# Four chained layers on eight cores: layer 0 in plain fp32 by row and column halves, values projected into the heads' layout, and new instruction orders

### Which function is being tuned?

```
# layer 0: cross attention over the transposed sample: 64 channels, 256 positions, 8 heads of 64
xn = norm over the 64 channels and 256 positions of x, times gamma, plus beta
q, k, v = Wq @ xn + bq, Wkv @ ctx + bkv          # q, k, v: 512 x 256
P = softmax(q_h.T @ k_h / 8)                     # 256 x 256 for each of 8 heads
x = x + Wo @ concat_h(v_h @ P.T) + bo
# layer 1: RWKV block
xa = ln(x); sx = shift(xa, state from ctx) - xa
five mixes xa + sx * (maa + m) -> w, k, v, r, g   # m through tanh and two small matmuls
s = w * s + k (x) v over 64 steps, 32 heads of 8 x 8;  y = r . (faaaa * k (x) v + s)
x = x + (groupnorm(y) * silu(g)) @ Wo.T
x = x + sigmoid(xr2 @ fWr.T) * (relu(xk2 @ fWk.T) ** 2 @ fWv.T)
# layer 2: self attention, cross attention (16 heads of 16, masks), MLP with gelu (256 -> 1024 -> 256)
scores = scores * mask - 10000 * (1 - mask);  probs = softmax(scores)
u = h @ w1 + b1;  x = x + gelu_tanh(u) @ w2 + b2
# layer 3: one-head cross attention, x + alpha * softmax(q k.T / 16) v w_o.T
```

### What does the change do?

All five instruction streams are written anew.

- Layer 0 uses plain fp32. Samples come in pairs, one in partitions 0 to 63 and one in 64 to 127. A product is two matmuls of 64 rows, one in each row half, that write different banks. Scores are taken for two heads of a sample at once (from each row half one). The values of the two samples of a pair go into the two column halves of one bank, which leaves no sum of halves behind them. The splits into high and low parts, the low part of the queries and the transfer that reads x a second time are gone. Half of the query and value copies are on VectorE.
- Main: the values of the 16-head attentions are projected straight into the layout that the heads read (values_by_parity), with no swap by DMA and no rearranging copies; their bias is folded into the output bias. The products of the context (ca_k, ca_v, x_k, x_v) are made inside layer 1. The scan's product with r moves from GpSimd to VectorE. The gelu is one ScalarE instruction instead of a chain over three engines. The group norm subtracts its mean in one matmul. The score and value matmuls of the attentions alternate between row and column groups from one instruction to the next.
- RUNS gives way to TURNS, which orders four to six streams on VectorE and TensorE: layer 0's parts, main of group 0, main of group 1. On TensorE main of group 1 has 71 pieces; 2 of them stand ahead of the last three pieces of main of group 0, 47 ahead of the last two and 54 ahead of the last one.

```diff
             def l0_scores(g, n, h):
...
-                for t in range(2):
-                    for c_part in (c_hi, c_lo):
-                        last = mm(bank[:, t * C:(t + 1) * C], q_parts[:, h, t * P:(t + 1) * P].bitcast(PART), c_part[:, n, :].bitcast(PART),
-                                  start=c_part is c_hi, stop=c_part is c_lo)
+            def l0_scores():
+                for u, (what, n, j) in enumerate(USES):
+                    banks_free(u)
+                    banks = use_banks(u)
+                    if what == "q":
...
+                        for i in range(2):
+                            for b2 in range(2):
+                                r = slice(D0 * b2, D0 * b2 + D0)
+                                last = mm(banks[b2][:, i * C:(i + 1) * C], qk[r, (2 * j + i) * P:(2 * j + i + 1) * P], xn[r, n, :], start=True, stop=True)
+                    elif what == "s":
...
+                        for qt in range(2):
+                            for e in range(2):
+                                last = mm(banks[e][:, qt * C:(qt + 1) * C], q0[D0 * e:D0 * e + D0, n % 2, j, qt * P:(qt + 1) * P], ctx_rows(n, e),
+                                          start=True, stop=True)
+                    else:
...
+                        for kt in range(2):
+                            last = mm(banks[kt], ctx_rows(n, kt)[:, kt * P:(kt + 1) * P], uv[D0 * kt:D0 * kt + D0, :], start=True, stop=True)
...
-                for kt in range(2):
-                    for e in range(2):
-                        last = mm(yp[D0 * e:D0 * e + D0, 0:C], v0[:, kt, (h + e) * D0:(h + e + 1) * D0], pt0[:, (h + e) % 4, kt, :],
-                                  start=h == 0 and kt == 0, stop=h == H0 - 2 and kt == 1)
+                        for kt in range(2):
+                            for b2 in range(2):
+                                last = mm(yp[D0 * b2:D0 * b2 + D0, 0:C], v0[:, b2, kt, h * D0:(h + 1) * D0], pt0[:, at_head[b2] % 8, kt, :],
+                                          start=h == 0 and kt == 0, stop=h == H0 - 1 and kt == 1)
...
+            def values_by_parity(g, to, wname, src, name):
+
+                for b in range(G):
+                    for t in range(CT):
+                        for e in range(2):
+                            last = mm(to[L * e:L * e + L, b * P:(b + 1) * P], src[:, t, b * L:(b + 1) * L], w(wname, t)[:, e * P:(e + 1) * P],
+                                      start=t == 0, stop=t == CT - 1)
...
-                        A(tb[g][:, 2 * c:2 * c + 2, :], ub[g][:, 2 * c:2 * c + 2, :], ACT.Square).then_inc(on(g, "usq"), 1)
...
-                        A(tb[g][:, 2 * c - 2:2 * c, :], tb[g][:, 2 * c - 2:2 * c, :], ACT.Tanh, scale=0.7978845608028654).then_inc(on(g, "uth"), 1)
+                        last = A(tb[g][:, j, :], R[g][c][:, i * TOK:(i + 1) * TOK], ACT.Gelu_apprx_tanh, bias=col("b1", j))
...
-                        GT(a2, a2, rT[g][:, t:t + 1, :].to_broadcast([P, 2, TOK]), ALU.mult).then_inc(on(g, "wkv_p"), 1)
+                def by_r(k):
+                    dve.wait_ge(*at(g, "wkv_s", k + 1))
+                    a2 = av[g][:, k // 4, 2 * (k % 4):2 * (k % 4) + 2].rearrange("p s b l -> p s (b l)")
+                    V.tensor_tensor(a2, a2, rT[g][:, k // 4:k // 4 + 1, :].to_broadcast([P, 2, TOK]), ALU.mult).then_inc(on(g, "wkv_r"), 1)
...
-            streams = main(0), chain(l0(1), main(1))
...
+            in_turns((l0_fold(), l0_scores(), l0_turn(), l0_values(), main(0), main(1)), TURNS["tensor"])
```

On every engine the two alternating streams become layer 0's parts and the two mains, each a stream of its own. Copies of the queries:

```diff
-                        last = A(q_parts[:, h].bitcast(PART), ring(g, RING_USE[g]["project", n, part] + i)[:, j * C:(j + 1) * C], ACT.Identity, bias=bq8[:, h:h + 1])
-                        last = V.scalar_tensor_tensor(q_parts[L:P, h].bitcast(PART), ring(g, u)[L:P, j * C:(j + 1) * C], bq8[L:P, h:h + 1], q_parts[L:P, h], ALU.add, ALU.subtract)
+                            last = A(q0[:, 0, 2 * j + i, :], use_banks(u)[0][:, i * C:(i + 1) * C], ACT.Identity, bias=bq8[:, 2 * j + i:2 * j + i + 1])
+                        V.tensor_tensor(q0[:, 1, 2 * j:2 * j + 2, :], two(use_banks(u)[1]), bq8[:, 2 * j:2 * j + 2].unsqueeze(2).to_broadcast([P, 2, C]),
+                                        ALU.add).then_inc(l0_qv, 1)
```

More of the change, by code:

```diff
@@ L29 @@
 from contextlib import ExitStack
-from itertools import chain
 import concourse.bass as bass
@@ L52 @@
 H0, D0 = 8, 64
+J0 = H0 // 2
 S1 = 8
 H2, D2 = 16, 16
+HP = H2 // 2
 KV = D2 + 1
@@ L94 @@
+USES = [u for pair in range(ALL) for u in l0_uses(pair)]
+G_USES = len(USES) // NG
+HEADS = [(n, 2 * j + e) for what, n, j in USES if what == "s" for e in range(2)]
+G_HEADS = len(HEADS) // NG
+TURNED_BY_ACT = [i % 4 != 3 for i in range(len(HEADS))]
+R_BY_POOL = [False] * 8
 PER = dict(
[L97 to L106, removed]
@@ L160 @@
[L160 to L171, removed]
@@ L172 @@
[L172 to L181, removed]
@@ L184 @@
[L184 to L194, removed]
@@ L195 @@
[L195 to L203, removed]
@@ new lines, in program @@
+        vec_step, act_step = new_sem("vec_step"), new_sem("act_step")
+        ld_x = [new_sem(f"ld_x{g}") for g in range(NG)]
+        ld_ctx = [new_sem(f"ld_ctx{g}") for g in range(NG)]
+        ld_qk, ld_vo, ld_id, ld_cols, ld_self, ld_rows = (new_sem(n) for n in ("ld_qk", "ld_vo", "ld_id", "ld_cols", "ld_self", "ld_rows"))
+        ld_w = [new_sem(f"ld_w{i}") for i in range(4)]
+        ld_s0 = [new_sem(f"ld_s0_{g}") for g in range(NG)]
+        ld_cmask = [new_sem(f"ld_cmask{g}") for g in range(NG)]
@@ L423, in program, with flat @@
[L423 to L429 removed]
+        four = [psum[:, 4:8], psum[:, 0:4]]
         def two(ap):
             return ap.rearrange("p (a b) -> p a b", a=2)
[L435 to L450 removed]
+        def flat(t):
+            return t.rearrange("p a b -> p (a b)")
@@ new lines, in use_banks, with use_before, turn_bank, count @@
+        def use_banks(u):
+            return bank[4:6] if u < G_USES and u % 2 else bank[0:2]
+        def use_before(u):
+            return u - 2 if u <= G_USES else u - 1
+        def turn_bank(i):
+            return bank[6] if i < G_HEADS and i % 2 else bank[2]
+        yp = bank[3]
+        stats = bank[3], bank[7]
+        def count(kind, u):
+            return sum(what == kind for what, _, _ in USES[:u + 1])
+        def exps_of(u):
+            return l0_exp, 2 * count("s", u)
+        def queries_of(pair, j):
+            return 2 * pair + j // 2 + 1
@@ new lines, in turned, with ctx_rows, in_turns @@
+        def turned(i):
+            a = TURNED_BY_ACT[i]
+            return (l0_pa if a else l0_pv), sum(t == a for t in TURNED_BY_ACT[:i + 1])
+        def ctx_rows(n, half):
+            t = c_n if n % 2 == half else c_w
+            return t[D0 * half:D0 * half + D0, n // 2, :]
+        def in_turns(streams, turns):
+            for s, steps in turns:
+                for _ in range(steps):
+                    next(streams[s], None)
+            for stream in streams:
+                for _ in stream:
+                    pass
@@ L452, in program, with times_r @@
+        def times_r(g, k):
+            a = R_BY_POOL[k]
+            return at(g, "wkv_p" if a else "wkv_r", sum(t == a for t in R_BY_POOL[:k + 1]))
         block = es.enter_context(nc.Block())
@@ new lines, in samples, with weights @@
+            def samples(g, dst, src, signal, swapped=False):
+                for r, o in pairs_of(g, src, swapped):
+                    sp.dma_start(dst[r, g * PAIRS:(g + 1) * PAIRS, :], o).then_inc(signal, 16)
+            def weights(dst, lo, hi, signal):
+                sp.dma_start(dst, wts_d[:, lo:hi]).then_inc(signal, 16)
+            samples(0, x_n, x, ld_x[0])
+            weights(fold_w[:, 0:N_QK], 0, N_QK, ld_qk)
+            weights(wts[:, 0:N_WTS0 - N_FOLD], N_FOLD, N_WTS0, ld_id)
@@ new lines, in _ @@
+            sp.dma_start(cols[:], cols_d).then_inc(ld_cols, 16)
+            samples(0, c_n, ctx, ld_ctx[0])
+            samples(0, c_w, ctx, ld_ctx[0], True)
+            weights(fold_w[:, N_QK:N_FOLD], N_QK, N_FOLD, ld_vo)
+            samples(1, x_n, x, ld_x[1])
+            samples(1, c_n, ctx, ld_ctx[1])
+            samples(1, c_w, ctx, ld_ctx[1], True)
+            weights(wts[:, N_WTS0 - N_FOLD:N_WTS1 - N_FOLD], N_WTS0, N_WTS1, ld_w[0])
+            for h in range(2):
+                sp.dma_start(selfm[h * L:(h + 1) * L, :], mask_self[0, 0]).then_inc(ld_self, 16)
@@ new lines, in _ @@
+            sp.dma_start(rows[:], rows_d.to_broadcast([P, N_ROWS])).then_inc(ld_rows, 16)
+            ends = [N_WTS1, WTS["ca_k"][0], WTS["sa_q"][0], N_WTS]
+            for i in range(3):
+                weights(wts[:, ends[i] - N_FOLD:ends[i + 1] - N_FOLD], ends[i], ends[i + 1], ld_w[i + 1])
+                if i == 0:
+                    for g in range(NG):
+                        for p in range(PAIRS):
+                            b = slice(g * G + 2 * p, g * G + 2 * p + 2)
+                            s0src = ctx[b, 2:2 + S1, :].rearrange("b s c -> b (s c)")
```

(197 more changed lines are left out.)

1317 lines of the change are left out of this document (534 added, 783 removed), and 36 rows, old and new, of tables (WTS, scalar, tensor, vector).

### Where does the old version spend its time?

One profiled execution on the slowest core, in us unless ns is written; L12 is line 12 of the kernel. 1 busy time (PEld: TensorE's weight loads), 2 busy tenths in 40 slices (PEclk: granted clock), 3 DMA queues, 4 the chain that ended last, 5 costly groups with the idle time before them and its releaser, 6 DMA issues.

```text
span 438.8 us, 6613 instructions; the slowest of 8 cores (419.4 to 438.8 us)
## 1 busy us (share of the span) xinstructions
PE 365.4 (83%) x2384; PEld 283.8 (65%) x2384; DVE 288.6 (66%) x600; ACT 203.4 (46%) x557; POOL 141.3 (32%) x142
## 2 busy tenths in 40 slices
PE   0699999968999877889878875688965998999994
PEld 0698777645687655566655732377844986887872
DVE  0798659594837986678543699875798338752632
ACT  0279998835667445775542200612415022731713
POOL 3016544620815537134205148000540005220500
PEclk9999999995999988989998966598865566788885
DMA  7998510000000000000010000001010000000001
GB/s 178 312 315 276 118 28 3 0 26 1 0 1 1 0 2 1 1 0 1 1 25 0 1 1 0 0 1 24 1 26 0 1 14 11 0 2 0 1 0 48
DMA packets 8751, 15.66 MB, mean 36 GB/s; under 512 B 3600, under 2 KB 7312, under 8 KB 8080
## 3 DMA queue, kind: packets, MB, share of 16 engines
q1 hardware_dynamic: 8720, 15.25, 12.3%
HBM read 13.67 MB, written 0.52 MB: 32 GB/s over the span
## 4 chain that ended last, share of the span: by engine, by line
PE 61%; DVE 24%; ACT 6%; issue 5%; DMA 2%; POOL 1%; SPq 0%; DVEq 0%; ACTq 0%
PE bank L627 7%; PE bank L701 7%; PE bank L709 7%; PE bank L644 6%; PE bank L660 5%; DVE av L1553 5%; PE bank L939 4%; PE bank L947 4%; PE bank L606 3%; PE bank L914 3%; DMA fold_w<-in_wts_dram 2%; PE bank L615 2%; PE bank L694 2%; ACT p L1046 2%; DVE av L1542 2%
## 5 line engine op out<-in xcount | busy, mean ns | idle before, releaser
L1235 POOL TENSOR_TENSOR p<-p,rs 128x512 f32<-128x512 f32 x64 | 65.8, 1051 | 95.6 <-DVE rs L1417 95.6
L1046 ACT ACTIVATE p<-bank,nm 128x256 f32<-128x256 f32 x128 | 59.6, 478 | 29.0 <-DVE nm L1410 27.8
L1410 DVE TENSOR_REDUCE nm<-bank 128x2 f32<-128x512 f32 x64 | 42.9, 686 | 26.8 <-PE bank L627 25.7
L627 PE MATMUL bank<-c_hi,q_parts 128*128 128x256 f32 x128 | 41.4, 344 | 7.1 <-DVE q_parts L1403 5.4
L644 PE MATMUL bank<-wts,p 128*128 128x128 f32 x256 | 39.8, 284 | 0.9 <-ACT pt L1061 0.8
L627 PEld LDWEIGHTS bank<-c_hi,q_parts 128*128 128x128 f32 x128 | 27.1, 212 | 15.1 <-issue 8.4
L660 PE MATMUL bank<-pt,v 128*64 128x256 f32 x256 | 34.5, 391 | 2.3 <-ACT pt L1061 2.3
L1249 POOL TENSOR_TENSOR rstd<-ve,nhalf 128x2 f32<-128x2 f32 x10 | 7.0, 701 | 90.7 <-DVE ve L1468 90.7
L627 PE MATMUL bank<-c_lo,q_parts 128*128 128x256 f32 x128 | 36.0, 303 | 0.0
L644 PEld LDWEIGHTS bank<-wts,p 128*128 128x128 f32 x256 | 29.6, 145 | 9.0 <-issue 6.2
L1021 ACT ACTIVATE q_parts<-bank,bq 128x256 fp32r<-128x256 f32 x64 | 25.4, 487 | 17.3 <-PE bank L606 17.3
(11 more groups left out here) (203 smaller groups left out, 786.8 us busy)
## 6 DMA issues: line engine op xcount, KB each, us to landing
wts<-in_wts_dram SPq DMA_DIRECT2D x4, 1856.0 KB, 23.4
x_d<-in_x_dram SPq DMA_DIRECT2D x4, 256.0 KB, 4.2
c_d<-in_ctx_dram SPq DMA_DIRECT2D x4, 256.0 KB, 6.6
wts<-in_wts_dram SPq DMA_DIRECT2D x1, 1024.0 KB, 12.4
kvrg<-kvrg SPq DMA_DIRECT2D x8, 128.0 KB, 2.3
fold_w<-in_wts_dram SPq DMA_DIRECT2D x1, 768.0 KB, 8.4
rows<-in_rows_dram SPq DMA_DIRECT2D x1, 640.0 KB, 11.6
x_t<-in_x_dram SPq DMA_DIRECT2D x4, 128.0 KB, 6.0
```

The lines of the kernel that those rows point to most:

```text
L627: last = mm(bank[:, t * C:(t + 1) * C], q_parts[:, h, t * P:(t + 1) * P].bitcast(PART), c_part[:, n, :].bitcast(PART), start=c_part is c_h ...
L1046: last = A(p0[:, h % 4, qt, :], ring(g, RING_USE[g]["scores", n, h])[:, qt * C:(qt + 1) * C], ACT.Exp, bias=nm0[:, h % 4, qt:qt + 1], accu ...
L1235: GT(p0[:, h % 4], p0[:, h % 4], rs0[:, h].unsqueeze(2).to_broadcast([P, 2, C]), ALU.mult).then_inc(on(g, "l0_P"), 1)
L1410: V.tensor_reduce(nm0[:, h % 4, :], two(ring(g, RING_USE[g]["scores", n, h])[:]), AX, ALU.max, negate=True).then_inc(on(g, "l0_nm"), 1)
```

### How long did it take before?

| | before |
|---|---|
| median of 3 runs | 432.11 us |
| profiled execution, span of its slowest core | 438.8 us |
| spans of the eight cores | 419.4 to 438.8 us |
| mean granted TensorE clock of the slowest core | 0.852 |
| TensorE matmul busy (share of span) | 365.4 us (83%) |
| VectorE busy | 288.6 us (66%) |
| ScalarE busy | 203.4 us (46%) |
| GpSimd busy | 141.3 us (32%) |
| chain that ended last, by engine | PE 61%, DVE 24%, ACT 6%, issue 5% |
| TensorE busy in layer 0's scores (c_hi, c_lo) | 41.4 + 36.0 us |
| TensorE busy in layer 0's query projection (x_hi, x_lo) | 18.9 + 17.2 us |
| TensorE busy in layer 0's value projection (c_hi, c_lo) | 7.5 + 6.8 us |
| TensorE busy in layer 0's sum of the two halves of y | 5.2 us |
| VectorE busy in the low part of the queries | 27.3 us |
| ScalarE busy in layer 0's exponentials and their sums | 59.6 + 26.5 us |

### What happened to the run time?

Change in run time: +4.6%.

The kernel after takes 450.94 us (median of 4 runs, 449.56 to 452.22), the kernel before beside it 432.12 us: ratio 1.0457, 95% interval 1.0405 to 1.051. The profiled execution has a span of 448.0 us on its slowest core; the cores lie between 441.7 and 448.0 us.

What follows compares the result with a forecast made beforehand. Bounds: TensorE and ScalarE, both full in group 0's layer 0, later TensorE alone at clock 0.60. Forecast: 85 us ahead, 180 for a main beside layer 0, 160 for one alone, with 7 us overlap: 418 us, range 396 to 440.

Steps and rivals of the forecast that it cites:

- 81 us of TensorE's work go from layer 0: Layer 0 on TensorE: scores, projections and sum of halves fall from 133 us to about 52, so 81 us go.
- The 133 us it started from: Layer 0 on TensorE: claimed cost before the change of scores, projections and the sum of halves, 133 us.
- the 52 that were estimated: Layer 0 on TensorE: scores, queries and values estimated at about 52 us after the change, if row halves overlap.
- Row halves overlap as column halves do: Layer 0 matmuls on TensorE: row halves assumed to overlap like the values' column halves, 135 ns per instruction.
- ScalarE loses 23 us with 48 of its 64 query copies: Layer 0 on ScalarE: 48 of 64 query copies of 487 ns go, 23 us; the exponentials stay.
- 12 us of them shorten group 0's layer 0, to 85 us: Group 0's layer 0 running alone: about 12 of ScalarE's 23 us go there; end near 85 us, not 95.
- A main alone takes 160 us: One group's main without the other beside it: 160 us, estimated from the durations of its steps.
- 180 us for a main beside layer 0: Main of group 0 with group 1's layer 0 hidden behind it: 180 us, estimated from the durations of its steps.
- 7 us of overlap in layer 3: Layer 3, where the otherwise separate mains overlap: 7 us taken off the sum.
- The strongest way to the other side: Mains: handovers between TensorE and VectorE leave both half idle; 175 us alone, 190 beside layer 0, 443 us total; no own chance.
- The chance given to a slower kernel, 0.22: Whole kernel: chance 0.22 of slower by over 1%, against 0.64 for faster by over 1% and 0.14 for within 1%.
- The product with r adds 0.7 us sixteen times to VectorE: Main's scans on VectorE: the product with r adds about 0.7 us sixteen times, beside scans of 0.96 us.

### Why was the prediction wrong?

The main cause of the outcome is the order of the work. The change lets main of group 1 begin when main of group 0 has all but ended, so that it has the engines to itself for 178.6 us, with TensorE busy for 67% of them. With the same instructions in an order that interleaves the two mains the kernel took 405.5 us instead of 450.9 us. The order costs 45 us. The new programs in an order that interleaves beat the kernel before by 27 us (432.3 to 405.5 us); the difference is the 19 us by which the change is slower. The 27 us are not the worth of the programs alone: their interleaved order is another one than before's too, and the new programs in before's own order were not run. With the mains one after the other the new programs took 49 us less than the old ones (480.8 against 529.5 us), so under neither kind of order is there a sign that they are slower in themselves.

Point by point:

- "81 us of TensorE's work go from layer 0" was wrong, by a misreading of the profile's page. The 133 us it started from added the busy times of the two groups of one line, high part and low part (41.4 + 36.0 us for the scores), but instructions of the two overlap, and each group counts the shared time. Taken by line, without doubling, the scores of before cost 48.2 us, the queries 20.9, the values 10.2 and the sum of halves 5.2, 84.5 us in all and not 133. After they cost 41.0, 9.8 and 9.0 us, 59.8 in all, 8 us over the 52 that were estimated. So 24.7 us went, and TensorE's total fell by 21.3 us. Nor did the 24.7 us show in time: with the mains interleaved the new programs ended layer 0 at 219.5 us, the old ones at 219.1 us, with main of group 0 at the same step.

```profile
0.00:439.00 439.00, 48.18 (x256) 38.60 (x256) 0.85 0.13 36
```
```profile
0.00:448.00 448.00, 40.99 (x256) 25.00 (x256) 0.88 0.10 29
```

(The line of the scores alone, before and after: behind the length of the stretch stand the busy times of TensorE and of its weight loads, each with its count.)

- "Row halves overlap as column halves do" was right. Here are the scores of two heads, one in each row half:

```profile
61.83 0.48 PE L467 MATMUL psum<-c_w,q 64*128 64x256 f32 x1
61.83 0.48 PE L467 MATMUL psum<-c_n,q 64*128 64x256 f32 x1
62.15 0.38 PE L467 MATMUL psum<-c_w,q 64*128 64x256 f32 x1
62.15 0.38 PE L467 MATMUL psum<-c_n,q 64*128 64x256 f32 x1
62.36 0.38 PE L467 MATMUL psum<-c_w,q 64*128 64x256 f32 x1
62.37 0.38 PE L467 MATMUL psum<-c_n,q 64*128 64x256 f32 x1
```

  The two halves start within 0.01 us of each other, and a pair follows the last after 0.21 us. The Trainium skill, page "TensorE: Matmul & The Clock Gate", section "Why this matters for your kernels", says that matmuls in different row groups run at the same time; by that rule, the trace agrees.

- "ScalarE loses 23 us with 48 of its 64 query copies" met the total by luck (203.4 to 179.7 us). The copies that went were worth 18.6 us (25.4 to 6.8 us, because the mean of 487 ns counts time that they share); copies of the values (8.8 to 4.8 us) are most of the rest.

```profile
L854 ACT ACTIVATE q<-psum,bq 128x256 f32<-128x256 f32 x16 | 6.8, 477 | 12.7 <-PE psum L461 12.7
```

  "12 us of them shorten group 0's layer 0, to 85 us" failed: it ended at 96.3 us, 93.9 before, which is 11 us of the miss. ScalarE was busy for 55.2 us of that stretch instead of 63.2 and simply idled more. That it had been the limit there was only argued from its 19 us of 20, and the run did not bear it out. In the stretch from 30 to 96 us VectorE's maxima waited 13.8 us for the scores (13.1 before), its reciprocals 10.7 us for the exponentials (2.0 before), and ScalarE's copies 7.2 us for the transposes (1.3 before). Which of these waits now sets the pace was not tried, so why the layer gained nothing stays open; the interleaved order of the same programs ended it at 95.8 us too.

- "A main alone takes 160 us" is the step that failed and turned the sign. It was added up from the durations of steps in before, where no main runs alone. Main of group 1, with little beside it but layer 3 of group 0, took 178.6 us. A part of the gap is TensorE's own pace: 16 instructions of a 256-column projection took 5.93 us there, at a granted clock of 0.68 (340 to 360 us), while groups of 8 of that shape followed each other every 2.10 us late in before (393.39, 395.49, 397.60 us), at a clock of 0.81. The rest is probably waits from engine to engine that adding durations leaves out, like those of 4 to 16 us in the timeline of this stretch; they were not summed. The other long term held: 180 us for a main beside layer 0, less 7 us of overlap in layer 3, was measured at 173.1 us. The forecast was 85 + 173 + 160 = 418 us, and what was measured is 96.3 + 173.1 + 178.6 = 448.0 us. The 18.6 us of the main alone take 418 to 437 us, past before's 432; the 11 us of group 0's layer 0 do the rest.

```profile
393.39 2.27 PE L709 MATMUL bank<-wts,mix 128*128 128x256 f32 x8
395.49 2.28 PE L947 MATMUL bank<-wts,av 128*128 128x256 f32 x8
397.60 2.27 PE L701 MATMUL bank<-ctxT,wts 128*128 128x256 f32 x8
```

- "The strongest way to the other side: a main alone leaves both engines half idle; 443 us" named the mechanism that came about, with 175 us for a main alone (178.6 measured), and was 8 us short. That it came so near is part luck: its 190 us beside layer 0 were 10 us too many (180 by the same count), and its 85 us ahead 11 us too few. The chance given to a slower kernel, 0.22, was low. What should have weighed more is a comparison that the page of before allowed: behind 219.1 us one main whole and one past its layer 1 took 219.7 us together, with TensorE 82% busy. An order that takes away that overlap had to earn its price elsewhere, and TensorE's savings in layer 0, read rightly, were a third of what the prediction put against it.

- "The product with r adds 0.7 us sixteen times to VectorE" held for its size (0.682 us, 10.9 us in all), but the scans beside it fell from 29.4 to 20.2 us, so VectorE paid 1.7 us for it.

The strength of the cause rests on three runs: interleaving the mains of the new programs gave back 45 us, running the mains of the old ones one after the other cost 97 us, and finishing group 1's layer 0 early without overlap of the mains cost 30 us instead of gaining. What was not parted is how the 27 us between the kernel before and the interleaved new one divide between the new order, layer 0, the attentions and the gelu; both end layer 0 at 219 us, so the gain shows only behind it. Nor was it parted how much of the 45 us is overlap and how much the clock.

### What carries over to other kernels?

In this kernel a stream of dependent small steps that passes from engine to engine needed a second independent stream beside it until the end. Before accepting an order, look at the last third of its slices and ask what else runs there. When work is taken out of programs, test the new programs in an order that keeps the old overlap before judging either: here a kernel 27 us faster than before was hidden behind an order that cost 45 us. Don't add the busy times of two groups of one line, or multiply a mean duration by a count, where instructions overlap: here the first made 133 us of 84.5 us, and the second 23 us of 18.6 us.

### What did the runs show of the hardware?

The granted clock differed much between stretches. TensorE's share of busy time and the granted clock were 86% and 1.00 (after, to 96.3 us), 80% and 0.85 (new programs interleaved, behind 219.5 us), 67% and 0.73 (after, behind 269.4 us), 65% and 0.68 (the old programs with their mains one after the other, behind 216.4 us). That is no rule: the kernel before had 82% and 0.75 behind 219.1 us. In it the low clock also lay on work without gaps. Of the two levels, 2.4 GHz is a granted clock of 1.00 and 1.2 GHz one of 0.50:

```profile
324.00:328.00 4.00, 2.73 (x33) 0.53 0.02 6
328.00:332.00 4.00, 0.00 (x0) 0.50 0.00 0
344.00:348.00 4.00, 4.00 (x56) 0.50 0.02 4
348.00:352.00 4.00, 4.00 (x28) 0.50 0.00 0
352.00:356.00 4.00, 4.00 (x12) 0.57 0.00 0
356.00:360.00 4.00, 4.00 (x19) 0.81 0.00 0
```

(before, in steps of 4 us: TensorE's busy time and count, then the clock.) TensorE stood idle from 328 to 332 us at the low level, and was still at it from 344 to 352 us, when it was busy all the time. Nor is the busy share independent of the clock: behind the end of layer 0 the same 1154 instructions were busy for 180.5 us at 0.75 (before) and for 202.0 us at 0.68 (its mains one after the other).

VectorE's scan, with two operands from SBUF, waits for a GpSimd instruction that is already running. In before, with GpSimd multiplying by r between the scans, and in after, with that product on VectorE (minimum, median, maximum ns):

```profile
L1553 DVE TENSOR_TENSOR_SCAN av<-wsh,av x32: 656/672/1685, 139.5 to 266.1; 128x256 f32<-128x256 f32 x32
```
```profile
L1337 DVE TENSOR_TENSOR_SCAN av<-wsh,av x32: 661/674/685, 130.3 to 318.7; 128x256 f32<-128x256 f32 x32
```

The median is the same and the longest is 1685 against 685 ns. One long scan of before, and the GpSimd product beside it:

```profile
250.85 1.27 POOL L1265 TENSOR_TENSOR av<-av,kvrg 128x512 f32<-128x512 f32 x1 [12.03 <-DVE av L1553]
251.27 1.40 DVE L1553 TENSOR_TENSOR_SCAN av<-wsh,av 128x256 f32<-128x256 f32 x1
```

The product had 0.85 us still to run when the scan started, and the scan took 0.73 us longer than the usual 0.67. Each of the 13 scans of before that took over 800 ns started while GpSimd was at work; in after no GpSimd work lies beside a scan, and none is slow. The Trainium skill, page "SBUF — State Buffer", section "Who interferes with whom", says that a VectorE instruction with two SBUF inputs contends with a GpSimd instruction that reads SBUF; by that rule, the trace agrees.
